# Experts with single gate and up banks, and the next batch's attention front in 512-column segments behind them in the same block

### What does this kernel compute?

```python
# layer 0, attention: 16 query heads of 16 features, 4 key/value heads
q, k, v = x @ Wq.T, x @ Wk.T, x @ Wv.T
q, k = rope(rmsnorm(q)), rope(rmsnorm(k))
att = einsum('bhqd,bhkd->bhqk', q, k) / sqrt(16)
att = where(causal, att, -inf)
att = softmax(50 * tanh(att / 50))          # the capped softmax
x = layernorm(x + (att @ v) @ Wo.T + bo)
...
# layer 3, experts: a shared expert (704 wide) and the best 2 of 8 (176 wide each)
shared = (silu(x @ Wsg.T) * (x @ Wsu.T)) @ Wsd.T * sigmoid(x @ wg.T)
routed = sum_e gate_e(x) * (silu(x @ W1e.T) * (x @ W3e.T)) @ W2e.T
x = layernorm(x + shared + routed)
```

### What does the change do?

- The projection, norm and rotary step and capped attention of layer 0 become one object (`Front`). It is issued once on its own for the first batch. For the others it is issued in the experts block of the batch before, on every engine behind all of the experts' instructions (its stamps start at 1000, theirs end at 300). Its result `Y` is a buffer that stays.
- The front lives in four PSUM banks. The segments have 4 tiles (512 columns, one bank) in place of 12, so each head has 9 in place of 3. The 16 heads are written out, not looped.
- The projection cuts the tokens in two parts tile by tile (ScalarE, then GpSimd), and the norm follows in three chunks of token tiles.
- The experts have one gate bank, one up bank and two sum banks. VectorE adds each step's sum to `X` and makes the high parts, which ScalarE made before.
- The ternary weights of layer 0 and the weights of layer 2 are kept in DRAM and loaded for each batch. The loop runs over three batches and the fourth is written out behind it.

```diff
+SEG0 = 4
+def blend(*programs):
+    ahead = []
+    for i, p in enumerate(programs):
+        s = next(p, None)
+        if s is not None:
+            ahead.append([s, i, p])
+    while ahead:
+        turn = min(ahead, key=lambda x: (x[0], x[1]))
+        yield turn[0]
+        s = next(turn[2], None)
+        if s is None:
+            ahead.remove(turn)
+        else:
+            turn[0] = max(turn[0], s)
...
+class Project:
+    def tensor(self, pe):
+        for t in range(NT):
+            yield self.when(t)
+            pe.wait_ge(self.split, t + 1)
+            if t >= 2:
+                pe.wait_ge(self.moved, t - 1)
...
+    def scalar(self, act):
...
+            nc.scalar.activation(self.high[t % 2][:, :, :], self.raw[:, :, t * P:(t + 1) * P],
+                                 ACT.Copy).then_inc(self.high_done, 1)
+            if t:
+                move(t - 1)
...
+    def gpsimd(self, pool):
...
+            self.nc.gpsimd.tensor_tensor(self.low[:, :, at], self.raw[:, :, at], f32(self.high[t % 2][:, :, :]),
+                                         ALU.subtract).then_inc(self.split, 1)
...
+class NormRope:
+    CHUNKS = ((0, 3), (3, 6), (6, 8))
+    def vector(self, dve):
...
+        for i, (a, e) in enumerate(self.CHUNKS):
+            yield self.when(i)
+            sums(i)
+            if i < 2:
+                self.rotate(nc.vector, links, a, e)
+            inverse(i)
+            if i < 2:
+                dve.wait_ge(self.scaled, i + 1)
+                self.normalise(nc.vector, a, e).then_inc(self.normed, 1)
...
+class CappedAttention:
+    D, NH, K0, ROWS, GW, NG, NSL, NPB = 16, 16, 256, 96, 32, 4, 2, 3
...
+        self.SEG = segments(SEG0, self.NG, self.place)
+        self.NS = len(self.SEG)
...
+        self.Pb = [sb(f"P{i}", [P, SEG0 * P]) for i in range(self.NPB)]
+        self.Tb = [sb(f"T{i}", [P, SEG0 * P]) for i in range(2)]
+        self.Sp = banks[0:2]
+        self.TP = banks[2][:, :].bitcast(BF16)
+        self.TO = banks[2][:, 0:self.NSL * P]
+        self.O = banks[3]
...
+    def tensor(self, pe):
...
+        def scores(n, s):
+            g = n * NS + s
...
+            if g >= 2:
+                pe.wait_ge(self.tanh_done, g - 1)
...
+        def weigh(n, s):
+            g = n * NS + s
+            pe.wait_ge(self.exp_done, g + 1)
...
+        for n in range(NH + 1):
+            after = self.split(n + 1) if n + 1 < NH else []
+            for s in range(NS):
+                yield self.seg(n, s)
+                if n < NH:
+                    scores(n, s)
+                if s == 1 and len(after) == 2:
+                    turn(*after[0])
+                if s == 3 and after:
+                    turn(*after[-1])
+                if s >= 2 and n < NH:
+                    weigh(n, s - 2)
+                if s < 2 and n:
+                    weigh(n - 1, NS - 2 + s)
+                if s == 5 and n:
+                    if after:
+                        pe.wait_ge(self.untangled, after[-1][1] + 1)
+                    turn_out(n - 1)
...
+    def scalar(self, act):
+        total = self.NH * self.NS
+        for g in range(total + 1):
+            yield self.when(g)
+            if g < total:
+                act.wait_ge(self.s_ready, g + 1)
+                if g >= 2:
+                    act.wait_ge(self.exp_done, g - 1)
+                nc.scalar.activation(self.Tb[g % 2][:, :], self.Sp[g % 2][:, 0:SEG0 * P], ACT.Tanh,
+                                     scale=0.25 / 50.0).then_inc(self.tanh_done, 1)
+            if g:
+                h = g - 1
+                act.wait_ge(self.tanh_done, h + 1)
+                if h >= self.NPB:
+                    act.wait_ge(self.pv_done, h - self.NPB + 1)
+                nc.scalar.activation(self.Pb[h % self.NPB][:, :], self.Tb[h % 2][:, :], ACT.Exp,
+                                     scale=50.0).then_inc(self.exp_done, 1)
...
+    def tensor(self, pe):
+        yield from blend(self.project.tensor(pe), self.norm.tensor(pe), self.attention.tensor(pe))
...
+        with nc.Fori(0, B - 1) as b, Core(nc) as whole:
+            batch(nc, whole, b, True, x_loaded, dram, out, W, WH, X, (XTH, XTL), Y, ident, negq, negk, ones, BIAS,
+                  diag, NA, e50, eps, ROPE, scratch)
+        with Core(nc) as whole:
+            batch(nc, whole, B - 1, False, x_loaded, dram, out, W, WH, X, (XTH, XTL), Y, ident, negq, negk, ones,
+                  BIAS, diag, NA, e50, eps, ROPE, scratch)
...
+                moe = Experts(nc, c, core, "h3", ring, X, XT, identf, both("wr"), W["idx"][:, :], eps,
+                              scratch["gates"], given, next_x, stamps((0.0, 0.0), (0.2, 40.0), (1.0, 246.0),
+                                                                       (1.2, 300.0)))
+                ahead = Front(nc, c, core, "next", raw, low, (xt_sent, 16), both("w0qkv"), Y0,
+                              (ident, identf, negk), e50, ROPE[0], lambda s: 1000.0 + s)
...
+                    @block.tensor
+                    def _(pe):
+                        weave(moe.tensor(pe), ahead.tensor(pe))
...
-        pg, pu, acc = [pb("pg", i) for i in range(2)], [pb("pu", i) for i in range(2)], [pb("acc", i) for i in range(4)]
+        self.pg, self.pu, self.acc = pb("pg"), pb("pu"), [pb(f"acc{i}") for i in range(2)]
...
+            if side == 0:
...
+                if n:
+                    pe.wait_ge(self.up_done if self.small(n - 1) else self.gate_done, n)
...
+            elif n:
+                pe.wait_ge(self.up_done, n)
...
+        def add(k, b):
...
+            for i in (2 * b, 2 * b + 1):
...
+                else:
+                    nc.vector.tensor_tensor(X[:, t, :], X[:, t, :], self.bank(i), ALU.add).then_inc(self.added, 1)
```

More of the change, by code:

```diff
@@ L50, with fresh, sbuf, psum @@
 CUT = 2304
+SEG0 = 4
+USED = {}
+def fresh(name):
+    USED[name] = USED.get(name, 0) + 1
+    return name + "x" * (USED[name] - 1)
+def sbuf(nc, name, shape, dt):
+    return nc.sbuf_tensor(fresh(name), shape, dt)
+def psum(nc, name, shape, dt):
+    return nc.psum_tensor(fresh(name), shape, dt)
 class Links:
@@ L145, in project_tokens @@
     with ExitStack() as c:
-        ps = [c.enter_context(nc.psum_tensor(f"{name}_ps{i}", [P, 512], F32)) for i in range(4)]
+        ps = [c.enter_context(psum(nc, f"{name}_ps{i}", [P, 512], F32)) for i in range(4)]
         with nc.Block() as block:
@@ L158, in _ @@
                 n = 0
+                if arrives:
+                    pe.wait_ge(*arrives)
                 for t in range(NT):
@@ L258, in _ @@
                 links = Links(pool, p_link)
[L259 to L269, removed]
                 rotate(nc.gpsimd, links, NT - PT, NT)
@@ new lines, with __init__, tensor, vector @@
+class Front:
+    def __init__(self, nc, c, core, name, raw, low, raw_loaded, W, Y, consts, e50, rope, pace):
+        sb = lambda n, shape, dt=F32: c.enter_context(sbuf(nc, f"{name}_{n}", shape, dt))
+        banks = [c.enter_context(psum(nc, f"{name}_bank{i}", [P, CH], F32)) for i in range(4)]
+        QK, V = sb("qk", [P, NT, 320]), sb("v", [P, NT, 64])
+        SV, SVT = sb("sv", [P, NT, 4, 32]), sb("svt", [P, 4, 2])
+        with ExitStack() as early:
+            SQ = early.enter_context(sbuf(nc, name + "_sq", [P, NT, 320], F32))
+            RT = early.enter_context(sbuf(nc, name + "_rot", [P, NT, 320], F32))
+            self.project = Project(nc, early, core, name + "_p", raw, low, raw_loaded, W, QK, V, SQ, banks,
+                                   lambda t: pace(t * 1.5))
+            ps = banks[3][:, 0:8].rearrange("p (h s) -> p h s", h=4)
+            self.norm = NormRope(nc, early, core, name + "_r", self.project.moved, QK, SQ, RT, V, SV, SVT, e50, *rope,
+                                 ps, lambda i: pace((6.0, 11.5, 14.5, 20.0, 26.0)[i]))
+        self.attention = CappedAttention(nc, c, core, name + "_a", self.norm, QK, V, SVT, Y, consts, banks,
+                                         lambda g: pace(30.0 + 1.5 * g))
+    def tensor(self, pe):
+        yield from blend(self.project.tensor(pe), self.norm.tensor(pe), self.attention.tensor(pe))
+    def vector(self, dve):
+        yield from blend(self.norm.vector(dve), self.attention.vector(dve))
+    def scalar(self, act):
+        yield from blend(self.project.scalar(act), self.norm.scalar(act), self.attention.scalar(act))
+    def gpsimd(self, pool):
+        yield from blend(self.project.gpsimd(pool), self.norm.gpsimd(pool), self.attention.gpsimd(pool))
@@ L838, in close_layer @@
             y_turned, y_taken = S("y_turned"), S("y_taken")
[L839 to L843, removed]
+            yp = [c.enter_context(psum(nc, f"{name}_yp{i}", [P, C], F32)) for i in range(2)]
+        ST = c.enter_context(sbuf(nc, name + "_st", [P, NT, 6], F32))
+        MV = c.enter_context(sbuf(nc, name + "_mv", [P, NT, 2], F32))
+        RS = c.enter_context(sbuf(nc, name + "_rs", [P, NT], F32))
+        NM = c.enter_context(sbuf(nc, name + "_nm", [P, NT], F32))
```

(141 more changed lines are left out.)

1120 lines of the change are left out of this document (734 added, 386 removed).

### Where does the old version spend its time?

The page is one execution under the profiler, slowest core; times in us unless marked ns, Lnnn a source line. Parts: engine busy times, 40 slices in busy tenths (PEclk is TensorE's granted clock), DMA queues, the critical chain, the costliest instruction groups (busy, mean ns, idle before and its releaser), DMA issues. The chain is left out here.

```text
span 4327.7 us, 81773 instructions
## 1 busy us (share of the span) xinstructions
PE 3471.5 (80%) x31570; PEld 2558.9 (59%) x31634; DVE 2254.1 (52%) x5239; ACT 2005.5 (46%) x2970; POOL 881.9 (20%) x1370
## 2 busy tenths in 40 slices
PE   0678979699668788969957788897995788797998
PEld 0455756477556565646845566564684557565677
DVE  5436558553434556754343545866434364585633
ACT  1684236343286334634239523563424943265342
POOL 2410112202330202120333010212033202121113
PEclk9898989799899898979979879897997989898899
DMA  6000000102200000010300000000030000001012
GB/s 256 8 1 30 6 1 2 42 2 98 67 1 1 30 6 1 1 42 11 124 32 1 30 1 6 2 12 32 23 122 21 1 30 6 1 2 42 1 62 93
DMA packets 47079, 134.97 MB, mean 31 GB/s; under 512 B 7142, under 2 KB 8552, under 8 KB 42888
## 3 DMA queue, kind: packets, MB, share of 16 engines
q1 hardware_dynamic: 46728, 130.24, 8.6%
HBM read 112.79 MB, written 17.43 MB: 30 GB/s over the span
## 5 line engine op out<-in xcount | busy, mean ns | idle before, releaser
L705 DVE TENSOR_REDUCE a_MX<-a_S 128x1 f32<-128x512 f32 (+3 forms) x1152 | 603.3, 553 | 146.7 <-PE a_S L526 86.0
L649 ACT ACTIVATE a_P<-a_S 128x1024 f32<-128x1024 f32 (+1 forms) x480 | 449.2, 938 | 443.6 <-PE a_O L560 214.9
L560 PE MATMUL a_O<-a_P,a_Vh 128*32 128x128 f32 (+1 forms) x11520 | 522.5, 281 | 137.9 <-ACT a_P L649 137.7
L496 PE MATMUL a_S<-a_QT,a_KT 99*128 99x128 bf16 (+6 forms) x3264 | 592.3, 281 | 0.6
L560 PEld LDWEIGHTS a_O<-a_P,a_Vh 128*32 128x32 f32 (+1 forms) x11520 | 348.3, 115 | 236.9 <-ACT a_P L649 173.1
L522 PE MATMUL a_S<-a_KT,a_QT 96*128 96x512 bf16 (+3 forms) x1152 | 406.3, 363 | 38.2 <-DVE a_MX L705 20.9
L496 PEld LDWEIGHTS a_S<-a_QT,a_KT 99*128 99x128 bf16 (+2 forms) x3328 | 280.7, 99 | 149.1 <-issue 64.0
L1951 POOL TENSOR_TENSOR h_hl<-h_g,h_hh 128x512 fp32r<-128x512 f32 (+1 forms) x136 | 176.6, 1299 | 751.7 <-ACT h_hh L1911 750.8
L638 ACT ACTIVATE a_T<-a_S 128x1536 f32<-128x1536 f32 x192 | 278.4, 1451 | 61.4 <-PE a_S L496 39.9
L649 ACT ACTIVATE a_P<-a_T 128x1536 f32<-128x1536 f32 x192 | 282.8, 1475 | 0.0
L502 PE MATMUL a_S<-negkb,ident 128*128 128x128 bf16 x1280 | 250.4, 223 | 15.0 <-issue 10.0
(11 more groups left out here) (368 smaller groups left out, 8273.9 us busy)
## 6 DMA issues: line engine op xcount, KB each, us to landing
h_shares<-gates SPq DMA_DIRECT2D x64, 256.0 KB, 4.4
f3uph<-cut_wup_h SPq DMA_DIRECT2D x16, 768.0 KB, 5.0
f3upl<-cut_wup_l SPq DMA_DIRECT2D x16, 768.0 KB, 6.5
f3dnh<-cut_wdn_h SPq DMA_DIRECT2D x20, 384.0 KB, 3.6
f3dnl<-cut_wdn_l SPq DMA_DIRECT2D x20, 384.0 KB, 4.6
h_shares<-gates SPq DMA_DIRECT2D x48, 96.0 KB, 2.6
X<-in_x SPq DMA_DIRECT2D x4, 1024.0 KB, 5.7
s_w1g_raw<-in_w1g SPq DMA_DIRECT2D x4, 1024.0 KB, 5.0
```

Source lines behind the costliest of these rows:

```text
L496: last = nc.tensor.matmul(dst, KT[0:r, u if kper else 0, j, kb * P:(kb + 1) * P], QT[0:r, u, j, qb * P:(qb + w) * P], start=first, stop=en ...
L560: last = nc.tensor.matmul(O[gr * GW:(gr + 1) * GW, sl * P:(sl + 1) * P], v, p, start=(s == 0 and r == 0), stop=True, skip_group_check=True)
L649: nc.scalar.activation(Pb[(u * NS + s) % NPB][:, 0:w], src[:, 0:w], ACT.Exp, scale=50.0 if cap else scale).then_inc(exp_done, 1)
L705: nc.vector.tensor_reduce(MX[:, qb, (a // 4):(a // 4) + 1], S1[(u * NC + ci) % 2][:, 0:(e - a) * P], AX.X, ALU.max).then_inc(mx_taken, 1)
```

### How fast was the old version?

| what | value |
|---|---|
| median of three runs | 4332.46 us |
| the profiled execution's own time | 4329.37 us |
| its span in the profile | 4327.7 us |
| mean granted TensorE clock | 0.902 of full speed |
| TensorE busy | 3471.5 us (80%) |
| VectorE busy | 2254.1 us (52%) |
| ScalarE busy | 2005.5 us (46%) |
| GpSimd busy | 881.9 us (20%) |
| DMA, mean over the span | 31 GB/s |

### Did it help?

Change in run time: +2.6%.

The changed kernel took 4445.61 us, the median of four runs (4434.8 to 4448.7), against 4332.18 us before: a ratio of 1.0258, with a 95% interval of 1.024 to 1.0276. That is slower by 113 us. The profiled execution has a span of 4446.8 us against 4327.7, so 119.1 us are to be found in the two traces.

The account below looks back on a forecast made before the run. The prediction took ScalarE to bound the capped attention and TensorE the experts. Its terms summed as 4332 + 136 + 24 - 44 + 10 = 4458 us; it predicted 4460 us, range 4405 to 4560.

Parts of the forecast that it names:

- 136 us for ScalarE's extra pairs: Capped attention: 144 segments a batch take 174 us on ScalarE against 140.5, so 136 us more over four batches.
- The price of 1.21 us a segment: Capped attention: one tanh and one exp of 512 columns on ScalarE, 1.21 us together, 174 us a batch.
- The 0.61: Capped attention: exp of 512 columns, reading SBUF, taken as 0.61 us from tanh's 597 ns and a 24 ns difference.
- The busy share of 19.54 in 20 us: Capped attention before the change: ScalarE busy 19.54 of 20 us, TensorE 14.84, so ScalarE was taken as the bound.
- 24 us for waits on TensorE: Capped attention: waiting for exp each time, turns and output transposes add 6 us a batch, 24 in all.
- The rival of 4600 us: Capped attention: each segment waits for TensorE, 1.5 us instead of 1.21, about 4600 us; no chance of its own.
- -44 us for the seam: Experts' norm to next first tanh: falls from 51 to 40 us, saving 11 a batch, 44 in all.
- The prediction's way to a faster kernel: Seam falls from 51 to 10 us, projection and norm hidden: 4304 us; faster by over 0.2% had chance 0.05.
- 10 us for the experts, the setup and the rest: Experts: still bound by TensorE with single banks; adds and larger setup cost 10 us together.
- The sign of the experts: Experts: counted as a loss, within the 10 us added for them with the adds and larger setup.

### Why was the prediction right, and where its terms were off?

The prediction was slower by 128 us, 4460 us; it was slower by 113 us, 4445.6 us. The main cause is the one that carried the sum: ScalarE bounds the capped attention, and the change gives it 144 pairs of tanh and exp a batch in place of 48 for the same 4608 x 16 columns. Each pair brings 0.35 us beside its columns, and the attention grows from 140.8 us to 174.6 us a batch, 135 us in four. With this one edit made in the kernel before, segments of 512 and not 1536 columns, it took 4496 us, 165 us slower, so the rest of the change is not needed to explain a loss.

Term by term:

- **136 us for ScalarE's extra pairs.** Measured 135. The price of 1.21 us a segment was the sum of two durations, 0.597 us for tanh and 0.61 for exp, and the period in the trace is 1.21 us. The 0.61 was a slip: 24 ns more than 597 is 0.62, and the exp took 622 ns, so the sum of the durations is 1.22 us, some 5 us more in all. But the reason given, that this is ScalarE's own time, held only in part. Two activations overlap by 0.1 us where the second has nothing to wait for, and the pair then takes 1.00 us. The other 0.2 us are a wait of tanh for the end of the exp issued just ahead, which reads the buffer that tanh writes. With a third buffer the changed kernel took 4366 us, 80 us less, 72 of them in the attention; the same third buffer in the kernel before gave 34 us. So the wait, paid 576 times and not 192, makes 46 of the 113 us lost. The other 67 us stay when both kernels have three buffers (4366 against 4299). The busy share of 19.54 in 20 us, from which the prediction read that ScalarE was full, doesn't show a wait of this kind: it is a gap of 0.1 us, and an overlap of 0.1 us that is missing.
- **24 us for waits on TensorE.** This term failed: measured about nothing. In a batch's attention ScalarE waited for scores once or twice, for 0.8 to 1.8 us. In the front the keys are turned only for each fourth head, and the two turns of a head stand behind different segments. With the small segments in the old loop, which turns both for every head behind one segment, ScalarE waited 16 to 18 times, 10.5 to 11.2 us a batch. That the turns make the difference was not tried alone. The rival of 4600 us, each segment waiting for TensorE, was far off: even with the wait for exp gone, the pairs went on at 1.09 us.
- **-44 us for the seam.** It was said that nothing of the front overlaps the experts, and that the seam goes from 51 to 40 us by the missing store and by the norm that runs along with the projection. Measured 51.4 to 38.9 us, 12.5 for each of three seams; the sum had counted four, but the first batch's front is no seam, and it gained 0.7 us. With the front in a block of its own each seam was 6.7 us longer, so about half of the gain is what one joining of the engines costs. The prediction's way to a faster kernel, a seam of 10 us, was never near. Part of the gain is a mere move: the jump back to the loop's start lay in this seam before, and lies now behind the attention.
- **10 us for the experts, the setup and the rest.** The sign of the experts was wrong: they got 3.2 us a batch shorter, 13 in all. The single banks cost nothing that shows. From just ahead of the first gate to the last down product TensorE stands idle for 2.9 of 148.0 us, in the first row, and stood idle for 4.8 of 150.7 us before, in the second (the columns are the stretch, its length, and the busy time of TensorE, its weight loads, VectorE, ScalarE and GpSimd, with the counts, then the granted clock and the DMA's share and rate). Which of the experts' edits does this was not tried.

```profile
2120.70:2268.70 148.00, 145.11 (x824) 124.46 (x822) 80.27 (x159) 27.36 (x42) 43.96 (x34) 1.00 0.29 99
```

```profile
2045.90:2196.60 150.70, 145.90 (x823) 125.57 (x821) 52.81 (x100) 47.38 (x78) 46.55 (x35) 0.99 0.31 100
```

- **What the sum left out:** the stretch from the attention to the experts, untouched in its arithmetic, is 35 us longer. With the experts' 13 us less that makes 22 us where the sum had 10. In the second and third batch TensorE stands still for 7.7 us at the start of the block that closes the attention, where it stood 4.1 us in the fourth batch and 2.0 us in the first, which are not entered by the loop's jump; before the change it stood 0.9 us there. It stands still again for 4.2 and 3.9 us, which fell to 1.1 and 1.4 us when the loads of 2 MB were asked for later. Most of the rest is in layer 1's scan (the recurrence of its mixer). Its TensorE work ran at a granted clock of 0.50 (1.2 GHz) for longer in all three looped batches of the changed kernel, as in the third batch of the kernel before, and each time that cost 5.5 us: the scan took 30.5 us and not 25. Here are 5 us out of the scan of the third batch, in the same columns, with the weights asked for at once, and then with them asked for later; the granted clock is the third number from the end:

```profile
2620.50:2625.50 5.00, 5.00 (x16) 3.50 (x16) 1.15 (x5) 1.02 (x3) 0.00 (x0) 0.50 0.00 0
```

```profile
2603.00:2608.00 5.00, 5.00 (x27) 3.18 (x26) 2.74 (x12) 2.95 (x9) 0.00 (x0) 1.00 0.00 0
```

But the loads don't decide this. With them asked for at once and a third buffer between tanh and exp, only the first batch's scan was slow, as with later loads; with the front in a block of its own only the fourth's. And in the kernel before, where no such loads are made, small segments alone had three slow scans of four, and three buffers alone two. So one to three scans of four are slow whichever kernel it is, and the 11 us that the two more of this trace cost may be chance. What sets the clock there no run settles.

That the total came within 15 us is in part luck: against the 24 us that didn't come stand 6 us less gain at the seams, counted once too often, and 12 us more for the experts and the stretch that nobody had priced.

The Trainium skill bears on two points. "ScalarE: Activation LUTs", section "What ACT_TABLE_LOAD costs", gives an activation with immediate operands 186 ns and 0.833 ns a column, and says that back-to-back ones overlap by about 93 ns. By that page 512 columns take an estimated 612 ns; the trace has 597 and 622. The overlap agrees too, with 0.1 us at each exp here, and it is half of what the wait for the exp ahead takes away. "Runtime: NRT & Kernel Launch", section "Instruction fetch mechanics", says that a taken branch whose target isn't in the window forces a fetch before execution goes on. The trace agrees as far as it shows this: TensorE's idle 7.7 us behind the loop's jump, against 4.1 and 2.0 us where the block, or its copy, is reached without one.

### What carries over to other kernels?

Where one engine makes both steps of a chain of two buffers, its second buffer doesn't help it: the write waits for the read issued just ahead, 0.2 us each time, and the smaller the pieces, the more often. A third buffer, 2 KB a partition for pieces of 512 columns, took that away (80 us less with 576 pieces, 34 us with 192), and the free PSUM banks that the small pieces were to buy bought nothing here, as no instruction of the other stage stood among them. Read it from the start times of consecutive instructions, not from the busy share, and before cutting a stage's pieces to a third, multiply what a piece costs beside its columns by the number of pieces.

### What did the runs show of the hardware?

From the start of an exp to the start of the tanh behind it ScalarE took 0.52 us at 512 columns where that tanh waited for nothing, and 0.71 us where it was held until the exp had ended; at 1536 columns 1.37 and 1.56 us. The difference, 0.19 us, is the same at both sizes.

Two loads of 1 MB each, asked for at a block's start, kept TensorE from going on for 3.1 us in the second and 2.5 us in the third batch, though none of its operands came from them. In the first and the fourth batch, with the same loads, it didn't happen. What it waited for is not in the profile.
